# Cross-attention with a feed-forward tail on one core: x of step 2 loaded earlier, keys in 2 KB pieces, and an even 375 keys a quadrant

## The edit

- Keys: from step 2 on, each load of 8 KB a partition becomes four loads of 2 KB a partition (step 0 keeps one, step 1 has two); each group has a semaphore of its own.
- From step 4 on, every quadrant gives 375 columns to the scores, three runs of 125. The nine keys a group and batch that quadrants 0 to 2 no longer hold are loaded once more, by a small DMA (`move_keys`), into partitions 125 to 127, on top of what the large loads put there. That DMA is issued when the group's large loads have landed, and VectorE's first turn of the step waits for it. Scores' columns beyond 375 are set to a very low value once, in step 3. Transposed probabilities and `attend` use 128 partitions rather than 125.
- Prologue: x of step 2 goes into `x_res` ahead of the signs, and is normalised in step 0 ahead of the turns of step 1; x of step 0, for the residual, is loaded after that. x of step 1 is loaded by ScalarE's queue. The spread of the first queries is ordered by quadrant, and scores of step 0 wait for less of it at a time; five warming matmuls ahead of step 0 are gone.
- The bias of the exponential takes one VectorE instruction in place of two.

```diff
+PIECES = (1, 2, 4)
+EVEN = 4
...
             def load_keys(p, par, g, loaded=None):
...
+                    n = KPG // PIECES[min(p, 2)]
+                    for k in range(0, KPG, n):
+                        dst, piece = keys[par][:, g, b, k:k + n, :], rows[:, k:k + n, :]
...
+                            sp.dma_start(dst, piece).then_inc(done, 16)
+            def move_keys(p, g):
+                par = p % 2
+                sp.wait_ge(keys_loaded[par][g], loads_of(p) * 32 + (PIECES[2] * 16 if is_last(p) and g == GROUPS - 1 else 0))
                 for b in range(2):
+                    at = p * (2 * S) + b * S + g * GK
+                    rows = ctx_rows[at:at + GK, :].rearrange("(q k) d -> q k d", k=KPG)[REST:REST + GAPS * QUAD, KPG - 1, :]
+                    sp.dma_start(keys[par][Q:128, g, b, 0:GAPS, :],
+                                 rows.rearrange("(i m) d -> i m d", m=QUAD)[:, 0:GAPS, :]).then_inc(keys_moved[par], 16)
...
-            load_x(0, x_res, x_res_loaded)
+            load_x(sp, 2, x_res, x_res_loaded)
             for c in range(C):
                 sp.dma_start(signs[c][:, :], sign[c * 128:(c + 1) * 128, :]).then_inc(sign_loaded, 16)
-            sp.wait_ge(xn_ready, 1)
-            load_x(1, x_norm, x_norm_loaded)
...
             for g in range(GROUPS):
                 load_keys(1, 1, g)
+            sp.wait_ge(xn_ready, 3)
+            load_x(sp, 0, x_res, x_res_loaded)
...
             def step(p, par, half):
+                if not (is_first(p) or is_last(p, 0)) and p + 1 >= EVEN:
+                    move_keys(p + 1, 0)
                 if not is_first(p):
                     sp.wait_ge(x1_ready, p)
-                    load_x(p, x_res, x_res_loaded)
-                if p < 3:
+                    load_x(sp, p, x_res, x_res_loaded)
+                if p in (1, 2):
                     next_x(2 * p + 2)
+                if not (is_first(p) or is_last(p, 0)) and p + 1 >= EVEN:
+                    move_keys(p + 1, 1)
+                    move_keys(p + 1, 2)
...
                 if js[0] == 0:
-                    dve.wait_ge(keys_loaded[par], half * 96 + par * 96 + (16 if is_last(p) else 0))
+                    if p >= EVEN:
+                        dve.wait_ge(keys_moved[par], (p - EVEN) // 2 * 96 + 96)
...
-                nc.vector.tensor_tensor(cmax[0:R, :], smax[0:R, :], crow[p % RING][0:R, :], ALU.add).then_inc(cmax_ready, 1)
-                dve.wait_ge(cmax_ready, p + 1)
-                nc.vector.tensor_tensor(ebias[0:R, :], crow[p % RING][0:R, :], cmax[0:R, :],
-                                        ALU.subtract).then_inc(ebias_ready, 1)
+                nc.vector.scalar_tensor_tensor(out=ebias[0:R, :], in0=smax[0:R, :], scalar=crow[p % RING][0:R, :],
+                                               in1=crow[p % RING][0:R, :], op0=ALU.add, op1=ALU.subtract,
+                                               reverse1=True).then_inc(ebias_ready, 1)
...
             c_column(0)
             x_normalise(1)
-            c_column(1)
+            x_stats(2)
+            dve.wait_ge(xstat_ready, 3)
+            x_aggregate(2)
...
                     turns(p, par, half, range(AHEAD + 1, J - 1))
-                    if ahead:
+                    if ahead and p > 1:
                         x_stats(ahead[0])
...
+                if p == EVEN - 1:
+                    dve.wait_ge(probsT_copied, (p + 1) * GROUPS)
+                    nc.vector.memset(
+                        scores[:, :, 0:KT_N * QUAD].rearrange("p i (g c) -> p i g c", g=GROUPS)[:, :, :, COLS:KPG * QUAD],
+                        LOW).then_inc(psum_set, 1)
                 if first:
-                    turns(*nxt, (0, 1, 2, 3))
-                elif not last:
+                    c_column(1, p)
+                    x_normalise(2)
+                    x_turn(2)
+                    turns(*nxt, (0, 1))
+                if not last:
                     turns(*nxt, (2, 3))
...
                 for j in range(J):
+                    if is_first(p):
+                        pe.wait_ge(first_q_spread_act, 2 * j + 2)
...
                     for i in range(QUADS):
-                        n = REST if i == QUADS - 1 else QUAD
...
+                            if p >= EVEN:
+                                columns = columns.rearrange("p (g c) -> p g c", g=GROUPS)[:, :, 0:COLS]
+                                k_rows = turned[rows, j % SLOTS, :, b, :, :].rearrange("p g k c -> p g (k c)")[:, :, 0:COLS]
...
-            keep_warm(scores[:, 0, :], 5, ident)
```

More of the change, by code:

```diff
@@ L38, in xattn_ffn_kernel @@
     GAPS = QUAD - REST
-    assert Q * KT_N == S and KPG == C and 96 < Q < 128 and T <= HALF and STEPS % 2 == 0 and 6 <= AHEAD <= SLOTS < J
+    COLS = GK // QUADS
+    assert Q * KT_N == S and KPG == C and GAPS == QUADS - 1 < KPG and COLS == KPG * QUAD - GAPS and T <= HALF and STEPS % 2 == 0 and 6 <= AHEAD <= SLOTS < J
     x_v = x.rearrange("(n b) t d -> n b t d", b=2)
@@ L100, in xattn_ffn_kernel @@
         smax = sb("smax", [128, 1])
-        cmax = sb("cmax", [128, 1])
         ebias = sb("ebias", [128, 1])
@@ L148, in xattn_ffn_kernel @@
         first_loaded = [sem(f"first_loaded{g}") for g in range(GROUPS)]
-        keys_loaded = [sem(f"keys_loaded{i}") for i in range(2)]
+        keys_loaded = [[sem(f"keys_loaded{i}_{g}") for g in range(GROUPS)] for i in range(2)]
+        keys_moved = [sem(f"keys_moved{i}") for i in range(2)]
         x_norm_loaded = sem("x_norm_loaded")
@@ L195, in xattn_ffn_kernel @@
         smax_ready = sem("smax_ready")
-        cmax_ready = sem("cmax_ready")
         ebias_ready = sem("ebias_ready")
@@ L252, in x_of, with load_x, loads_of, ends @@
             return ([2], [3, 4], [5, 6])[p] if p < 3 else [p + 4] if p < STEPS - 4 else []
+        def load_x(queue, p, dst, loaded):
+            src = x_v[bass.ds(p, 1)].rearrange("n b t d -> (n b) t d")
+            for b in range(2):
+                queue.dma_start(dst[b * HALF:b * HALF + T, :], src[b]).then_inc(loaded, 16)
+        def loads_of(p):
+            return sum(PIECES[min(u, 2)] for u in range(2 - p % 2, p + 1, 2))
         @block.sync
         def _(sp):
+            def ends(p, b, g):
+                return is_last(p) and b == 1 and g == GROUPS - 1
@@ L256, in load_keys @@
             def load_keys(p, par, g, loaded=None):
+                done = loaded or keys_loaded[par][g]
+                at = p * (2 * S) + g * GK
                 for b in range(2):
[L258 to L266, removed]
@@ L268, in load_x @@
-            def load_x(p, dst, loaded):
-                src = x_v[bass.ds(p, 1)].rearrange("n b t d -> (n b) t d")
+                    rows = ctx_rows[bass.ds(at + b * S, 128 * KPG), :] if not ends(p, b, g) else ctx_rows[at + b * S:at + b * S + GK, :]
+                    rows = rows.rearrange("(q k) d -> q k d", k=KPG)
+                    n = KPG // PIECES[min(p, 2)]
+                    for k in range(0, KPG, n):
+                        dst, piece = keys[par][:, g, b, k:k + n, :], rows[:, k:k + n, :]
+                        if ends(p, b, g):
+                            sp.dma_start(dst[0:MAIN], piece[0:MAIN]).then_inc(done, 16)
+                            sp.dma_start(dst[MAIN:Q], piece[MAIN:Q]).then_inc(done, 16)
+                        else:
+                            sp.dma_start(dst, piece).then_inc(done, 16)
@@ L270, in load_x @@
+            def move_keys(p, g):
+                par = p % 2
+                sp.wait_ge(keys_loaded[par][g], loads_of(p) * 32 + (PIECES[2] * 16 if is_last(p) and g == GROUPS - 1 else 0))
                 for b in range(2):
-                    sp.dma_start(dst[b * HALF:b * HALF + T, :], src[b]).then_inc(loaded, 16)
+                    at = p * (2 * S) + b * S + g * GK
+                    rows = ctx_rows[at:at + GK, :].rearrange("(q k) d -> q k d", k=KPG)[REST:REST + GAPS * QUAD, KPG - 1, :]
+                    sp.dma_start(keys[par][Q:128, g, b, 0:GAPS, :],
+                                 rows.rearrange("(i m) d -> i m d", m=QUAD)[:, 0:GAPS, :]).then_inc(keys_moved[par], 16)
@@ L281, in _ @@
             sp.wait_ge(x_zeroed, 2)
-            load_x(0, x_norm, x_norm_loaded)
+            load_x(sp, 0, x_norm, x_norm_loaded)
             for g in range(GROUPS):
                 load_keys(0, 0, g, loaded=first_loaded[g])
-            load_x(0, x_res, x_res_loaded)
+            load_x(sp, 2, x_res, x_res_loaded)
             for c in range(C):
                 sp.dma_start(signs[c][:, :], sign[c * 128:(c + 1) * 128, :]).then_inc(sign_loaded, 16)
-            sp.wait_ge(xn_ready, 1)
-            load_x(1, x_norm, x_norm_loaded)
             sp.wait_ge(setup_mm, C)
@@ L294, in _ @@
                 load_keys(1, 1, g)
+            sp.wait_ge(xn_ready, 3)
+            load_x(sp, 0, x_res, x_res_loaded)
             def next_x(u):
                 sp.wait_ge(xn_ready, u)
-                load_x(u, x_norm, x_norm_loaded)
+                load_x(sp, u, x_norm, x_norm_loaded)
```

(112 more changed lines are left out.)

## The computation

```python
def attention(text, features, Wq, bq, Wk, bk):
    Q = einsum('btx,dx->btd', text, Wq) + bq
    K = einsum('bpx,dx->bpd', features, Wk) + bk
    attn = softmax(einsum('btd,bpd->btp', Q, K) / sqrt(512), axis=-1)
    return einsum('btp,bpd->btd', attn, features)

def ffn(x, sign, scale):                     # sign is a 512 x 512 matrix of +1 and -1
    return einsum('bsi,io->bso', x, sign) * softplus(scale)

def reference(x, ctx, ...):                  # x: (32, 56, 512), ctx: (32, 1500, 512)
    x = x + attention(layernorm(x), ctx, Wq, bq, Wk, bk)
    x = x + ffn(layernorm(x), sign, scale)
    return x
```

## The kernel as it stood

| | before |
|---|---|
| median of 3 runs | 497.45 us (495.93 to 497.83) |
| profiled execution's own time | 495.8 us |
| its span | 494.2 us |
| PE (TensorE) busy | 484.1 us, 98% |
| DVE (VectorE) busy | 387.6 us, 78% |
| ACT (ScalarE) busy | 303.4 us, 61% |
| chain that ended last | PE 81%, DMA 8%, DVE 6%, ACT 2% |
| DMA moved | 115.65 MB, mean 234 GB/s |
| granted TensorE clock | 0.9 or more in all 40 slices |

### Profiler output for the unedited kernel

The page is one execution under the profiler, slowest core; times in us unless marked ns, Lnnn a source line. Parts: engine busy times, 40 slices in busy tenths (PEclk is TensorE's granted clock), DMA queues, the critical chain, the costliest instruction groups (busy, mean ns, idle before and its releaser), DMA issues.

```text
span 494.2 us, 13365 instructions
## 1 busy us (share of the span) xinstructions
PE 484.1 (98%) x5690; PEld 275.4 (56%) x5690; DVE 387.6 (78%) x624; ACT 303.4 (61%) x796; POOL 32.1 (7%) x92
## 2 busy tenths in 40 slices
PE   7999999999999999999999999999999999999997
PEld 4565464574736556473645647474655647364545
DVE  2798989879888969888896978888797777778623
ACT  3295668556684966667595766668486626456420
POOL 1100010101001010000101000000100000000000
PEclk9999999999999999999999999999999999999999
DMA  8996855918567391937649193855819284680000
GB/s 280 419 378 277 326 234 188 383 45 336 213 246 324 131 417 61 377 155 295 273 154 409 53 411 131 319 230 202 367 53 423 94 341 190 255 294 20 21 19 19
DMA packets 22336, 115.65 MB, mean 234 GB/s; under 512 B 3481, under 2 KB 3705, under 8 KB 9993
## 3 DMA queue, kind: packets, MB, share of 16 engines
q1 hardware_dynamic: 21776, 114.75, 59.8%
q10 hardware_dynamic: 502, 0.06, 0.1%
HBM read 111.13 MB, written 3.67 MB: 232 GB/s over the span
## 4 chain that ended last, share of the span: by engine, by line
PE 81%; DMA 8%; DVE 6%; ACT 2%; SPq 1%; issue 1%; DVEq 0%
PE attended L847 31%; PE scores L872 28%; PE bank_c L811 8%; DMA keys<-in_ctx 5%; DVE turned L505 3%; PE scores L832 2%; PE bank_a L882 2%; PE bank_a L881 2%; PE bank_a L885 2%; PE scores L902 2%; DMA x_norm<-in_x 2%; DMA keys<-in_L_xattn_Wq 2%; ACT probs L419 1%; DVE gmax L586 1%; PE bank_b L832 1%
## 5 line engine op out<-in xcount | busy, mean ns | idle before, releaser
L505 DVE STREAM_TRANSPOSE turned<-keys 128x768 f32<-128x768 f32 x244 | 219.4, 947 | 3.3 <-DMA keys<-in_ctx 2.3
L872 PE MATMUL scores<-turned,qT 32*56 32x384 f32 (+1 forms) x3072 | 171.0, 478 | 0.8 <-DVE turned L505 0.7
L847 PE MATMUL attended<-keys,probsT 125*56 125x512 f32 x768 | 168.2, 594 | 0.9 <-ACT probsT L378 0.9
L872 PE MATMUL scores<-turned,queries_of 32*56 32x384 f32 (+1 forms) x1024 | 162.2, 478 | 0.0
L378 ACT ACTIVATE probs<-probs 32x128 f32<-32x128 f32 (+1 forms) x240 | 72.1, 300 | 75.5 <-DVE probs L626 70.0
L872 PEld LDWEIGHTS scores<-turned,qT 32*56 32x56 f32 x3072 | 90.2, 124 | 50.3 <-issue 20.6
L847 PEld LDWEIGHTS attended<-keys,probsT 125*56 125x56 f32 x768 | 52.5, 130 | 104.4 <-issue 102.8
L378 ACT ACTIVATE qT<-queries_of 32x448 f32<-32x448 f32 (+2 forms) x182 | 95.6, 525 | 8.5 <-DVE queries_of L578 2.3
L872 PEld LDWEIGHTS scores<-turned,queries_of 32*56 32x56 f32 x1024 | 63.0, 124 | 26.3 <-issue 18.2
L419 ACT ACTIVATE probs<-scores,ebias 120x512 f32<-120x512 f32 x48 | 32.5, 685 | 52.1 <-DVE ebias L593 52.1
L378 ACT ACTIVATE xnT<-xn_turned 32x128 f32<-32x128 f32 (+1 forms) x192 | 56.4, 294 | 8.1 <-DVE xn_turned L548 3.6
(11 more groups left out here) (120 smaller groups left out, 339.7 us busy)
## 6 DMA issues: line engine op xcount, KB each, us to landing
keys<-in_ctx SPq DMA_DIRECT2D x95, 1024.0 KB, 8.6
x_norm<-in_x SPq DMA_DIRECT2D x32, 112.0 KB
x_res<-in_x SPq DMA_DIRECT2D x32, 112.0 KB
out<-x1n SPq DMA_DIRECT2D x30, 112.0 KB
keys<-in_ctx SPq DMA_DIRECT2D x1, 896.0 KB
keys<-in_L_xattn_Wk SPq DMA_DIRECT2D x1, 768.0 KB, 6.6
keys<-in_L_xattn_Wq SPq DMA_DIRECT2D x1, 768.0 KB, 8.5
probsT<-in_L_ffn_sign SPq DMA_DIRECT2D x2, 256.0 KB, 20.4
```

Of the source, the lines that this page charges most:

```text
L505: nc.vector.transpose(turned[:, j % SLOTS, :, :, :, :].rearrange("p g b k c -> p (g b k) c"), keys[par][:, :, :, :, QUAD * j:QUAD * (j + 1 ...
L847: mm = pe.matmul(attended[b * HALF:b * HALF + T, :], probsT[0:Q, k, b * HALF:b * HALF + T], keys[par][0:Q, g, b, k - KPG * g, :], start=(k ...
L872: mm = pe.matmul(columns[b * HALF:b * HALF + T, :, :, 0:n], q, turned[rows, j % SLOTS, :, b, :, 0:n], start=(j == 0), stop=(j == J - 1))
```

## A guess before measuring

TensorE was taken to set the pace in a steady step, with VectorE arriving early. From 497.45 us, 2.9 for the scores and 2.0 for the prologue came off, giving 492.5 us, range 489.5 to 495.5.

## On the chip

Slower: a run takes 3.1% more time than it did.

| | before | after |
|---|---|---|
| median | 496.21 us (495.20 to 497.83, 6 runs) | 512.91 us (509.98 to 519.26, 6 runs) |
| ratio after to before | | 1.0314, 95% interval 1.0286 to 1.0342 |

The change is slower by 3.1%, some 15.6 us. Two of the six executions of the changed kernel, at 518.8 and 519.3 us, were slow ones that the ratio leaves out, and the profiled execution is one of them, so its rows are read here for order and cause, and what a part of the change costs is taken from the timed runs.

A forecast was written before the change was run, and what follows sets the result against it.

The forecast's parts named there:

- The step that failed: Load path: step 6's keys land about 4.5 us before their first turn; small loads take perhaps half, VectorE's 2.32 us adds room.
- VectorE's idle 2.32 us: VectorE's residual in a steady step sat idle 2.32 us until attend ended, counted as extra room for late keys.
- strongest way to slower: Key loads: 2 KB pieces at 300 GB/s, not about 420, give about 505 us; slower by over 0.5% had chance 0.11.
- Scores: 0.25 us a step from 384 to 375 columns, 2.9 us in all: TensorE's scores, 10.49 us a step, shorten with the widest quadrant: 0.25 us a step, about 2.9 us on twelve steps.
- Prologue: 2.0 us: VectorE's work on x of step 2 moves ahead of step 1's key turns and scores, saving net about 2.0 us.

## Afterwards

### Why the prediction was wrong

The forecast was 492.5 us, about 1% faster; measured were 512.91 us, 3.1% slower. **The main cause is the cutting of the key loads from 8 KB to 2 KB a partition. With whole 8 KB loads and everything else of the change kept, the kernel took 493.65 us, 0.55% faster than before.** The pieces cost 18.3 us in all: 8.6 by themselves, and the rest only together with the small loads, which put a few more keys on top of the large loads for the even quadrants of 375 columns. Point by point:

- *The step that failed: keys land about 4.5 us before they are needed, the small load on top takes about half of that, and VectorE's idle 2.32 us come on top.* It left the landing where it was in the kernel before, so that the cutting of the loads stood at nothing in the sum. In the changed kernel's trace a step's keys landed about 23 us after the first issue and not 17, and the first turns waited 4.58 us for them; TensorE's weight loads for the scores waited 23.3 us for turns in all, where they had waited 5.9. With the small loads and the even quadrants taken out but the pieces kept, the kernel still took 503.01 us; with the pieces taken out as well, 493.57.
- *The forecast named the mechanism as its strongest way to slower: pieces at 300 GB/s, some 505 us.* It had the direction, and gave "slower" a chance of only 0.11. From first issue to landing the rate was 273 GB/s. The forecast took the whole loss to be a longer transfer that ends in late turns. Two more things were missed, both on SyncE's queue, which works in program order. First, 16 loads ahead of the x of step 5 took 9.38 us to issue where four took 4.24; its statistics came some 6 us later, and most of the 8.6 us that pieces cost without small loads was there by step 3. Second, with the small loads the queue became a ring: keys land, small load, turns, result, store, x load, next keys. One round took 29.8 us in the trace where TensorE's step had taken 28.5. From the store of step 3 to that of step 10 the changed kernel took 30.03 us a step; with the pieces but no small loads it took 28.47, with whole loads and small loads 28.26. That the small loads need pieces to do harm is measured: they cost 8.7 us with pieces and nothing that can be measured with whole loads. That the ring is how they do it is read from the chain; the order of SyncE's queue was not changed in a run.
- *Scores: 0.25 us a step from 384 to 375 columns, 2.9 us in all.* The single term was right, 10.49 to 10.26 us at best. As a sum it did not arrive: with whole loads the kernel with even quadrants took 493.65 us and the one without 493.57. Over steps 4 to 11 the scores took 10.57 us on average in the first and 10.56 in the second. In the first, turns waited 15.1 us for the small loads, in the second 1.1 us, and single scores of the first lasted up to 11.28 us. Which of its waits gives the gain back is not shown.
- *Prologue: 2.0 us.* With whole loads of 8 KB, no small loads and no even quadrants, which leaves the prologue and the shorter exponential bias of the change, the kernel took 0.9965 of before (0.9936 to 0.9994), 0.3 to 3.2 us less. The forecast 2.0 lies in that interval.
- *Why pieces land late.* Both the packets and the number of loads count: 12 loads a step took 499.6 us with 4 KB a partition and 505.5 with 2 KB; 24 loads of 2 KB took 512.9. In the traces of the two kernels with 12 loads most of their distance lies in the later steps: from step 3 to step 10 a step took 29.21 us with 2 KB and 28.14 with 4 KB. The Trainium skill, DMA: Bandwidth & Descriptors, under "Measured (HBM→SBUF, 128 partitions, SWDGE, issued from GpSimd)", says to batch transfers to 1 MiB or more. These runs, on SyncE's queue, agree in direction: 1 MB loads 493.65 us, 256 KB loads 512.91; that two kernels with loads of 512 KB lie 5.9 us apart shows that the size of a load is not all of it.

### What to carry to other kernels

A large load that is cut in pieces costs the queue that issues it, and everything behind it in program order, even where DMA has idle time on average: read from the trace how long first issue to landing takes, and what stands behind the loads. Ahead of adding a DMA in series, draw the ring from a load through its consumer to the next load on that queue, and compare one round of it with the step: here a small load in series cost nothing where the step still took as long as without it (28.26 us with whole loads and 28.14 with 4 KB pieces, against 28.23), and with 2 KB pieces every step grew, to 29.21 and 30.03 us. A saving of 2% in one stage of the engine that sets the pace did not come through here: gaps in the same stage took it back.

### What the runs showed of the hardware

- With 128 partitions and one queue, loads of 8 KB a partition held 410 to 437 GB/s. Loads of 2 KB a partition settled at 358 to 413 GB/s (24 loads of 256 KB) and 372 to 420 GB/s (12 loads of 512 KB), and took several microseconds to get there.
- Loads of 32 partitions by 8 KB moved only about 220 GB/s, and the kernel took 648.07 us. The Trainium skill, SBUF — State Buffer, section "Door 1: The DMA port swizzle (why `[64,N]` ≈ `[32,N]`)", says that 32 partitions reach 8 of the 16 ports. The trace agrees with that as a bound: near 220 GB/s against up to 437 with 128 partitions.
- After TensorE had waited for a late x, its granted clock was 0.62 over 8 us in place of 1.00, and 16 matmuls took 4.75 us in place of 3.22.
